# Routing moved under the next element's attention, row numbers scattered in place of rows, x streamed (gated cross-attention and top-2 experts, one core)

### What does this kernel compute?

```python
x = x + tanh(g_xattn) * xattn(layernorm(x), ctx_768, Wq, Wk, Wv, Wo, bo)   # softmax over 1024 keys, 8 heads
x = x + tanh(g_ffn)  * moe(layernorm(x), ...)

def _moe_forward(x, gate_w, w1, b1, w2, b2, ws1, bs1, ws2, bs2):
    scores = softmax(xf @ gate_w.T)                       # 8 experts
    topk_w, topk_idx = top_k(scores, 2); topk_w = topk_w / (topk_w.sum(-1) + 1e-20)
    h = relu(einsum('td,efd->tef', xf, w1) + b1)          # 256 -> 512
    eo = einsum('tef,egf->teg', h, w2) + b2               # 512 -> 256
    y = einsum('te,teg->tg', comb, eo)
    return y + relu(xf @ ws1.T + bs1) @ ws2.T + bs2       # shared expert
```

### Which lines change?

The four stages stay, with these differences.

- x is no longer held: three buffers `xb` of one element are filled by SP in turn (`x_load`), and x1, x after the first residual sum, goes to DRAM (`x1_store`). `acc` is filled again from there after the attention.
- Routing of element b is placed in the attention of element b+1, on every engine, in fixed steps: second statistics in window 1 (steps 3, 5, 7, 8), normalization in window 1 step 13 and window 2 step 0, transposes (`turn`) in window 2 steps 10 and 12, gate in window 3 step 3, `route` in six parts in window 3 steps 4 to 10, rank in step 10, slots in steps 11 and 13. Only the last element's routing stands behind the attention. The layernorm of the next x moves from window 1 to window 0 (steps 7 to 11), its normalization to window 1 steps 0 and 10.
- The normalized rows go to DRAM in token order (`xn2_store`), and transposed too, for the shared expert (`xn2T_store`). What is scattered are row numbers, 4 bytes each: eight indirect transfers per element, of element b-2 in window 0 of element b (`scatter`, `T_SCATTER`).
- Behind the attention the row numbers of all tiles come back in one gather, are turned and split (`tile_ids`). Each tile then gathers its rows from `xn2_dram` by an indirect transfer, and scatters its result rows to token order in `y_dram` by another (`tile_get`, `tile_put`, four buffers each). `combine` reads them by plain transfers (`yg`).
- The shared expert runs over whole elements (512 columns): elements 0 to 3 between attention and tiles, beside the last element's routing, 4 to 7 after the tiles. The biases b2 and bs2 are added by VectorE and GpSimd instead of a matmul. Loops over tiles and groups are written out.

```diff
+            def scatter(b, n):
+                c, t = n % 2, n // 2
...
+                nc.gpsimd.indirect_dma_start(
+                    ids_dram, bass.IndirectOffsetOnAxis(ap=slot_i[b % 2][:, c, t:t + 1], axis=0),
+                    ids[:, b * TT + t, c:c + 1], None).then_inc(scattered[b % 2], 16)
...
+            def tile_get(j):
+                need(pool, c_xt, j - XS + 1)
+                nc.gpsimd.indirect_dma_start(
+                    xs[j % XS][:], None, xn2_dram, bass.IndirectOffsetOnAxis(ap=tok_i[:, j:j + 1], axis=0)
+                    ).then_inc(xs_in[j % XS], 16)
+            def tile_put(j):
+                pool.wait_ge(c_y, j + 1)
+                nc.gpsimd.indirect_dma_start(
+                    y_dram, bass.IndirectOffsetOnAxis(ap=id_i[:, j:j + 1], axis=0), ys[j % XS][:], None
+                    ).then_inc(ys_out[j % XS], 16)
...
+                if EARLY < j <= EARLY + TOK_TILES:
+                    mine = acc[:, j - EARLY - 1, :]
+                    nc.gpsimd.tensor_tensor(mine, mine, tgbs2[:], ALU.add).then_inc(acc_bs, 1)
...
+                        if w == 1 and t in T_BN2 and not first:
+                            x1_stats(b - 1, T_BN2.index(t))
+                        if w == 1 and t == T_LN2 and not first:
+                            x1_sums(b - 1)
+                        if w == 1 and t == T_LN2 + 1 and not first:
+                            x1_variances(b - 1)
+                        if (w, t) in T_XN2 and not first:
+                            x1_normal(b - 1, T_XN2.index((w, t)))
+                        if w == 3 and t in T_ROUTE and not first:
+                            route(b - 1, T_ROUTE.index(t))
+                        if w == 3 and t == T_SLOTS and not first:
+                            slots(b - 1)
...
+                        if w == 2 and t in T_YT and not first:
+                            turn(b - 1, T_YT.index(t))
+                        if w == 3 and t == T_GATE and not first:
+                            gate_product(b - 1)
+                        if w == 3 and t == T_RANK and not first:
+                            rank_product(b - 1)
...
+            load_shared(0)
+            load_shared(1)
+            load_experts(0, 3, 0)
+            spread_sums(BATCH - 1, PAIRS - 1)
+            sp.wait_ge(pv_done, BATCH * STEPS)
+            load_acc(0, 1, 0)
+            load_acc(1, EARLY, 1)
+            load_experts(3, E, 1)
...
+            pe.wait_ge(ws_in, 32)
+            pe.wait_ge(p_hi_ok, BATCH * STEPS)
+            first_product(0)
+            pe.wait_ge(mx_done, KH * BATCH * HEADS * TT)
+            second_product(0)
+            for t in range(TT):
+                out_product(BATCH - 1, t)
+            first_product(1)
+            for c in range(DCH):
+                turn(BATCH - 1, c)
+            second_product(1)
+            gate_product(BATCH - 1)
+            first_product(2)
+            rank_product(BATCH - 1)
+            second_product(2)
+            for n in range(3, EARLY):
+                first_product(n)
+                second_product(n)
...
+            for n in range(2):
+                combine(n)
+            add_shared(4)
+            for n in range(2, 5):
+                combine(n)
+            add_shared(5)
+            combine(5)
+            combine(6)
+            add_shared(6)
+            combine(7)
+            add_shared(7)
...
-T_BN, T_LN, T_RSTD, T_XN, T_XT = (8, 9), 10, 12, (13, 15), (3, 4)
+T_BN, T_LN, T_RSTD, T_XN, T_XT = (7, 8), 9, 11, (0, 10), (3, 5)
+T_BN2, T_LN2, T_RSTD2, T_XN2, T_YT = (3, 5), 7, 11, ((1, 13), (2, 0)), (10, 12)
+T_GATE, T_GEXP, T_ROUTE, T_RANK, T_SLOTS = 3, 5, (4, 6, 7, 8, 9, 10), 10, 13
+T_SCATTER = (0, 0, 1, 1, 2, 2, 12, 13)
```

More of the change, by code:

```diff
@@ L449, in _ @@
+            nc.gpsimd.affine_select(out=earlier[:], in_=earlier[:].bitcast(F32), compare_op=ALU.is_gt, fill=0.0, base=0,
+                                    pattern=[[1, P]], channel_multiplier=-1).then_inc(b_const, 1)
             for b in range(BATCH):
                 element(b, b == 0, b == BATCH - 1)
+            for n in range(2 * TT - 2):
+                scatter(BATCH - 2, n)
             norm_pair(BATCH - 1, PAIRS - 1)
[L453 to L454 removed]
@@ L498, in _ @@
-            for i in range(2):
-                pool.wait_ge(ys_out[i], 16 * TILES // 2)
-            gather(0, 0)
-            gather(1, 1)
-            with pool.Fori(2, GROUPS - 1, 2) as g:
-                for i in range(2):
-                    gather(pool.snap(g + i), i)
+            for n in range(2 * TT - 2, 2 * TT):
+                scatter(BATCH - 2, n)
+            rstd2_of(BATCH - 1)
+            for n in range(2 * TT):
+                scatter(BATCH - 1, n)
+            for i in range(2):
+                pool.wait_ge(scattered[i], 16 * TT * BATCH)
@@ L817, in element @@
                     for t in range(WIN):
+                        if w == 3 and t == T_RANK + 1 and not first:
+                            slots_read(b - 1)
                         if t < T_MS:
@@ L1025, in tables @@
-                step(nc.vector.reduce_sum(back[:].rearrange("p c t -> p (c t)"), delta_c[:], AX.X))
-                step(nc.vector.tensor_tensor(back[:], back[:], slot[:], ALU.add))
-            def later(g, k):
-                return g + k if isinstance(g, int) else dve.snap(g + k)
-            def group(g, i, last=False):
-                slots(g, i)
-                weights_out(g)
-                if not last or i == 0:
-                    route(later(g, 1))
-                if not last:
-                    layernorm(later(g, 2), i)
-                if last and i == 1:
-                    tables()
-                add_shared(g, g, 0)
@@ L1049, in _ @@
-            dve.wait_ge(b_init, 3)
-            route(0)
-            for g in range(2):
-                group(g, g)
-            with dve.Fori(2, GROUPS - 3, 2) as g:
-                for i in range(2):
-                    group(dve.snap(g + i), i)
-            for i in range(2):
-                group(GROUPS - 2 + i, i, True)
-            def rows_back(g, i):
-                nc.vector.tensor_copy(back_i[i][:], back[:, :, span(g)]).then_inc(back_ok, 1)
-            for g in range(2):
-                rows_back(g, g)
+                step(nc.vector.tensor_scalar(spare[:], count[:], float(P), float(2 * YROWS), ALU.mult, ALU.add))
```

1049 lines of the change are left out of this document (545 added, 504 removed).

### What does the profiler show before the change?

One profiled execution on the slowest core, in us unless ns is written; L12 is line 12 of the kernel. 1 busy time (PEld: TensorE's weight loads), 2 busy tenths in 40 slices (PEclk: granted clock), 3 DMA queues, 4 the chain that ended last, 5 costly groups with the idle time before them and its releaser, 6 DMA issues. The chain is left out here.

```text
span 1667.1 us, 23889 instructions
## 1 busy us (share of the span) xinstructions
PE 1538.0 (92%) x6360; PEld 1153.7 (69%) x6361; DVE 970.7 (58%) x1873; ACT 860.7 (52%) x1606; POOL 885.3 (53%) x762
## 2 busy tenths in 40 slices
PE   5999999999999999999999999678887999999987
PEld 2767777767777776776776777456664777777665
DVE  6687687677677667767668666634443222222244
ACT  2777677668668767766767768501111222222211
POOL 2578568568667667667667758724432000000186
PEclk8999999999999999999999999877778999999989
DMA  6121121112112112111112111033233212121144
GB/s 199 26 52 45 26 54 49 26 33 70 27 26 71 32 27 58 39 33 51 33 39 57 27 32 45 14 126 102 101 125 106 63 63 66 63 66 63 57 149 138
DMA packets 74760, 103.21 MB, mean 62 GB/s; under 512 B 19113, under 2 KB 53042, under 8 KB 74546
## 3 DMA queue, kind: packets, MB, share of 16 engines
q1 hardware_dynamic: 67250, 84.19, 17.9%
q0 software_dynamic: 6144, 16.79, 3.1%
q10 hardware_dynamic: 1280, 1.19, 0.3%
HBM read 52.58 MB, written 24.25 MB: 46 GB/s over the span
## 5 line engine op out<-in xcount | busy, mean ns | idle before, releaser
L432 POOL TENSOR_TENSOR p_lo<-probs,p_hi 128x512 fp32r<-128x512 f32 x512 | 660.1, 1305 | 327.0 <-ACT p_hi L565 318.6
L777 DVE TENSOR_REDUCE mhalf<-psMS 128x1 f32<-128x512 f32 x512 | 351.4, 688 | 148.0 <-PE psMS L1183 138.9
L563 ACT ACTIVATE probs<-bank 128x512 f32<-128x512 f32 x512 | 307.6, 601 | 181.4 <-PE bank L1219 167.1
L565 ACT ACTIVATE p_hi<-bank 128x512 fp32r<-128x512 f32 x512 | 305.9, 598 | 0.0
L1218 PE MATMUL bank<-q,k 128*128 128x512 f32 x512 | 225.3, 440 | 18.3 <-DVE q L787 18.3
L1183 PE MATMUL psMS<-k,q 128*128 128x512 f32 x512 | 205.6, 403 | 10.6 <-DVE mhalf L777 8.3
L1232 PE MATMUL bank<-p_hi,v_hi 128*128 128x512 f32 x512 | 204.2, 399 | 7.8 <-POOL p_lo L432 7.8
L1234 PE MATMUL bank<-p_lo,v_hi 128*128 128x512 f32 x512 | 203.5, 397 | 0.0
L1219 PE MATMUL bank<-q,k 128*128 128x512 f32 x512 | 202.5, 396 | 0.0
L1233 PE MATMUL bank<-p_hi,v_lo 128*128 128x512 f32 x512 | 201.8, 394 | 0.0
L491 POOL TENSOR_TENSOR mark<-minus_half 128x1 f32<-128x1 f32 x32 | 7.3, 227 | 310.9 <-issue 310.3
(11 more groups left out here) (198 smaller groups left out, 2301.3 us busy)
## 6 DMA issues: line engine op xcount, KB each, us to landing
k<-k SPq DMA_DIRECT2D x64, 256.0 KB, 3.7
xs<-slots_dram SPq DMA_DIRECT2D x72, 128.0 KB, 2.0
results_dram<-ys SPq DMA_DIRECT2D x72, 128.0 KB, 1.7
q<-q SPq DMA_DIRECT2D x64, 128.0 KB, 2.3
denp<-rden_dram SPq DMA_DIRECT2D x64, 128.0 KB, 2.8
w<-in_w1T SPq DMA_DIRECT2D x8, 512.0 KB
w<-in_w2T SPq DMA_DIRECT2D x8, 512.0 KB
out<-acc SPq DMA_DIRECT2D x8, 512.0 KB, 3.4
```

Of the source, the lines that this page charges most:

```text
L432: nc.gpsimd.tensor_tensor(p_lo[:, n % NP, :], probs[:, n % NB, :], p_hi[:, n % NP, :].bitcast(F32), ALU.subtract).then_inc(p_lo_ok, 1)
L563: nc.scalar.activation(probs[:, n % NB, :], psS[n % 2], ACT.Exp, scale=SCALE).then_inc(exp_done, 1)
L565: nc.scalar.activation(p_hi[:, n % NP, :], psS[n % 2], ACT.Exp, scale=SCALE).then_inc(p_hi_ok, 1)
L777: nc.vector.reduce_max(mhalf[:, h % 2, half, t:t + 1], psM[j % 2], AX.X).then_inc(mx_done, 1)
```

### How long did it take before?

| | us |
|---|---|
| runs: median (lowest to highest of 3) | 1670.62 (1668.03 to 1670.87) |
| profiled execution, its span | 1668.91, 1667.1 |
| PE, PEld busy | 1538.0, 1153.7 |
| DVE, ACT, POOL busy | 970.7, 860.7, 885.3 |
| mean granted TensorE clock | 0.956 |

### Faster or slower?

New time over old: 0.9649, so faster.

| | before | changed kernel | forecast |
|---|---|---|---|
| runs: median (lowest to highest of 4) | 1670.71 (1668.03 to 1670.87) | 1611.81 (1609.76 to 1615.74) | 1593 (1535 to 1645) |
| ratio to before | | 0.9649 [0.9636, 0.9662] | |
| profiled execution, its span | 1668.91, 1667.1 | 1612.06, 1610.3 | |

The change is faster by 3.5%. The time lies in the range, 19 us above the forecast.

A forecast was written before the change was run, and what follows sets the result against it. Attention and tiles were held bound by TensorE's queue, routing and gather back by small steps waiting for each other. Span 1667.1 + 54 - 111 + 0 - 21 = 1589, with 1.8 and 1.7 added 1593 us (1535 to 1645).

The forecast's parts named there:

- Tiles and tail: 72 expert tiles stay 4.16 us each, +0 (0 to +5); after them 76 us (64 to 86) instead of 97.1, -21.
- rival 4: Tiles: GpSimd's gather and scatter descriptors held up by VectorE, 2.2 us each, a tile some 4.9; 1643 us; chance 0.07.
- TensorE's own work: Attention, elements 1 to 7: transposes and gate passes 1.0 to 1.9, taken 1.4 each by kind, ranking 0.5; 3.0 us per element.
- The layernorms: Attention windows 0 and 1: moving x's layernorm costs about zero, the second turns 4.1 into some 4.9; +0.8 us per element.
- Routing: Attention window 3, steps 4 to 13: ten of 31 VectorE instructions slowed; TensorE waits 4.2 us (0 to 8.7) per element.
- nothing between as a rule: Attention window 3: VectorE's small operations should take 0.15 us or near 1.2, with nothing between.
- GpSimd, ScalarE, SP: Attention: scatters, copies, exp and SP's four 0.5 MB transfers per element cost TensorE zero, up to 0.5 if late.
- The sign that I gave: Attention ends at about 1130 us, with TensorE's added idle in window 3, named after the ranking product or row maxima.
- Up to 8 late, and I take 3: Before the tiles: spreading the last softmax sums, issued behind 5 MB of weights, adds 3 us to a stretch of 83.
- Rival 2: Row lists and loads around the tiles take longer: 105 and 88 us instead of 83 and 76; 1627 us; chance 0.16.
- Rival 1: Attention: small operations fit, little beyond TensorE's own 3 us per element (+20); stretches 75 and 68; 1542 us; chance 0.18.
- Rival 3: Attention window 3: GpSimd blocks all 31 routing steps, TensorE waits some 30 us per element; 1775 us; chance 0.07.

The follow-up runs named there:

- the run with the short low part: Changed kernel with GpSimd, after the first few, subtracting one column instead of 512 for the low part of the probabilities (old numbers used): 1557.16 us, ratio 0.9318.
- the run with the late layernorm: Changed kernel with biases, scatters, ranking product and load order moved, plus the second layernorm later (window 1 steps 8 to 12, window 2 steps 0, 1): 1581.4 us.

### Why was the prediction right or wrong?

**Tiles and tail: right, the tail in part by luck.** 302.4 and 73.0. In the tail TensorE waited for the combinations of element 4 until 17.0 us after the tiles, where I had 19. The 6 us by which the sixth element's input was to be late did not come, no input was waited for. Instead the sixteen passes behind that wait ran at a granted clock of 0.5 and took 6.75 us, where the next ones took 3.7. The gathers and scatters of GpSimd cost the tiles nothing; of rival 4 nothing was seen, TensorE's only wait of weight being for the first tile's rows:

```profile
PE bank L1458 <- DMA xs<-xn_dram,tok_i: 6.0, 1, 6.0
L560 POOL DMA_INDIRECT y_dram<-ys,id_i x71 | 69.7, 982 | 113.4 <-DVE ys L1177 110.9 <-issue 2.4
L554 POOL DMA_INDIRECT xs<-xn_dram,tok_i x70 | 68.2, 974 | 27.4 <-PE bank L1458 18.5 <-issue 8.9
```

GpSimd has 160.5 us of the 302.4, 2.2 per tile where I had bounded it by 3.9. A gather is issued in 0.97 us, as in the earlier trace rows. The case of the Trainium skill (SBUF — State Buffer, "SBUF: two separate sides") in which VectorE holds up the descriptors of GpSimd's transfers does not show in these rows.

**Attention: the sum near, two terms missing.** Of the forecast's 8.0 us per element (9.5 measured):

- TensorE's own work: 3.0 forecast; 0.63 in the steps of the transposes, 1.70 in that of the gate, and 0.7 for the ranks, by which step 10 is longer than before (2.10 against 1.40) in the run with the short low part, where nothing is waited for. 3.0 together, with the gate dearer and the transposes cheaper than I had them.
- The layernorms: 0.8 forecast. Window 1, steps 4 to 7, gained 2.7 and its end lost 1.6, so 1.1. The reading of the earlier trace rows, that the layernorm of the next x made the 4.1 us of before, was too strong: only 2.8 of them stand in window 1, and the 6.9 us in all at `p_lo` are waits for GpSimd, in windows 2 and 3 for the most part. In the changed kernel window 1 has 3.5 us of waits per element, now behind the layernorm of x1.
- Routing: 4.2 forecast, 3.5 measured: 1.8 at the ranking product, 0.9 in steps 4 to 9 and 13 to 15, and 0.8 in steps 11 and 12, which I had not priced. There nothing is waited for. But in elements 1, 2 and 5 the granted clock fell to the lower level just behind the ranking wait, and the two steps took 6.7 us instead of 5.2, as these two stretches of elements 2 and 3 show (columns as in the earlier trace rows):

```profile
432.67:439.40 6.73, 6.73 (x24) 5.36 (x24) 3.70 (x10) 3.22 (x6) 2.62 (x3) 0.75 0.06 23
574.56:579.74 5.18, 5.18 (x25) 4.22 (x24) 3.85 (x10) 3.11 (x6) 2.67 (x3) 1.00 0.08 29
```

  The mechanism of the wait is shown by the run with the short low part. Its size was too high, because 6 of the 31 operations were held up, by 3.3 us together (from their means in the two runs), not ten by 6. The sentence "nothing between as a rule" is wrong: the same operations lie anywhere from 0.15 to 1.27, such as 0.28 for a copy or 0.88 for a sum, by what is left of GpSimd's 1.3 when they come.
- "GpSimd, ScalarE, SP", a term of zero: this step failed. GpSimd itself had the room that I worked out, and the low part cost TensorE 1.1 us in all. But the scatters stand just ahead of the copy of k and the sums on SP, and these landed up to 3.3 us late; VectorE waits for them in order. That is 2.0 us per element. The sums of window 2, late with a store and a load just ahead that I had called free, belong to the same step, though they cost TensorE little. I had asked who is late on the issuing engine, not who shares the DMA engines with a transfer that somebody waits for in order. Whether the scatters delay the copy of k, behind which the sums go, or the sums themselves was not told apart.

The sign that I gave, that TensorE's added idle would stand in window 3, holds for the 12.6 us at the ranking product; most of the rest stands in windows 0 and 1. The routing term, 0.7 too high, and the start up to element 1, which is 1.7 us shorter than before, hide a part of the 2.0 that was missing, so +60.6 against +54 is no proof of the steps.

**Before the tiles: the term that failed.** "Up to 8 late, and I take 3" for the spreading of the last sums behind the weights. The weights are indeed worth 2.0 to 4.2 (1.8 us without them, 3.8, 4.6 and 6.0 with them, in kernels with the biases out of the way). What I left out are 3.15 MB of biases on ScalarE's queue, whose issue waits for the attention's last product and so falls on the moment of the sums, and again the scatters. Together it took 14.6 us instead of 1.8, and TensorE stood for 12.4 of them. With the order of the transfers mended the stretch is 89.9, and 85.6 in the run with the late layernorm, beside the forecast of 83 (73 to 97). Rival 2, "latencies and loads at the turn" with 105, named the right suspects in bulk; the 98.4 lies between it and the forecast.

**The other rivals.** Rival 1 (the small operations fit) needed GpSimd to leave VectorE alone; in the run in which it mostly does, elements 1 to 6 are 8.4 us shorter each. Before was not run that way, so this is not the price of the change alone. Rival 3 (all 31 held up) fell: reciprocals, the two searches for maxima and what reads from PSUM kept to 0.15 to 0.20.

### What carries over to other kernels?

When a transfer is put into a busy stretch, look for each small transfer that an engine waits for in order and ask what is in flight then on every queue: neither another queue nor a place ahead in one's own order protects 2 KB from 3 MB, and 4-byte scatters count too. Taking away the largest suspect by moving it back only helps if nothing that it now stands in front of is needed sooner; order by time of use. And VectorE's free time beside a busy GpSimd is less than its idle time: an operation of 0.2 us can cost up to 1.3 there, and moving it gained little in the three places tried here. Last, price a wait of TensorE with the clock that follows it: in elements 1 to 6 three of the six waits at the ranking product cost 1.5 us more behind them in this way.

### What did the runs show of the hardware that I had not expected?

A 2 KB transfer on SP took 14.6 us beside 3.15 MB on ScalarE's queue, and 16.2 with no weights just ahead of it, against 1.8 alone; scatters were in flight in both. Six scatters of 128 four-byte numbers, each issued in 1.0 us by GpSimd and landing in 2.6 to 7.1, held up a following 2 KB by 0.4 to 3.3 us; four that ended 2.8 us ahead of it, with no copy of k between, did not. GpSimd's 128x512 subtraction costs VectorE 611 ns on a 128x256 normalization (1018 against 407). And sixteen gate products of 8 columns follow each other every 0.11 us (112 of them are 12.9 us busy), so that their step is 1.7 us longer, nearer to the 1.92 of the earlier trace rows than to the 1.4 that I took.
